# Preparing a mixture-of-experts stage inside the last attention steps, with loops written out

## What was changed

The split experts' weights get fixed places in a slab that during attention holds the attention's own weights and the q/k tile. In the last attention steps SyncE loads the raw weights of one expert at a time into other tiles that are no longer used (`stage`), and ScalarE and VectorE split them there. The tile table is made in the last attention step and the 16 padding stores follow it, still in the attention block. Padding rows are copied from an input in DRAM and no longer from a tile that was loaded first; the constant areas are copied in attention step 4, issued by ScalarE. The load of the second-layer weights (`w2e`) stays at the start of the expert block. Both hardware loops are written out.

```diff
@@ embedding block
-            for n in range(2 * NB + 1):
+            for n in range(NT):
                 body(n, n % NB, n // NB)
...
-            with eng.Fori(2, NT // NB - len(chunks) // NB) as i:
-                for k in range(NB):
-                    body(i * NB + 1 + k, (1 + k) % NB, i + (1 + k) // NB)
@@ attention block, all engines
-            for i in range(5):
-                step(i, i % 2, True, i >= 1, True, i >= 2, i >= 3)
-            with eng.Fori(2, STEPS // 2 - 1) as m:
-                step(m * 2 + 1, 1, True, True, True, True, True)
-                step(m * 2 + 2, 0, True, True, True, True, True)
-            for i in range(STEPS - 2, STEPS + 3):
-                step(i, i % 2, i < STEPS, i <= STEPS, i < STEPS - 1, i <= STEPS + 1, True)
+            for i in range(STEPS + 3):
+                step(i, i % 2, i < STEPS, 1 <= i <= STEPS, i < STEPS - 1, 2 <= i <= STEPS + 1, i >= 3)
@@ attention block, SyncE
+                if i == STEPS - 1:
+                    sp.wait_ge(front_free, STEPS * FRONT)
+                    load_experts(0)
+                    for t in range(TILES):
+                        sp.wait_ge(rel_out[t], 16 * STEPS)
+                    load_experts(1)
+                    sp.wait_ge(res_done, STEPS)
+                    load_experts(2)
+                    sp.wait_ge(lg_free, STEPS * TILES)
+                    load_experts(3)
+                if i == STEPS:
+                    sp.wait_ge(back_done, (STEPS - 1) * BACK + 6)
+                    for c in range(4, EXPERTS):
+                        sp.wait_ge(xw_done, c - 3)
+                        load_experts(c)
...
+            def load_experts(c):
+                for there, name in zip(stage[c], ("w13_a", "w13_b", "w13_t")):
+                    sp.dma_start(there, T[name][:, SHW + 384 * c:SHW + 384 * c + 384]).then_inc(we_in[c % 4], 16)
+
             program(sp, step)
+            sp.wait_ge(tab_done, 1)
+            for k in range(SE // 2):
+                row = sp.value_load(places.pad_row[0:1, k:k + 1], min_val=0, max_val=NSLOT * SLOT_ROWS - 128)
+                sp.dma_start(pay[bass.ds(row, 128), :], T["pads"][128 * (k % EXPERTS):128 * (k % EXPERTS) + 128, :]).then_inc(
+                    pad_out, 16)
             sp.wait_ge(out_st, 16 * STEPS)
             sp.wait_ge(scat, 16 * NSLOT * TILES * STEPS)
+            sp.wait_ge(static_out, 48)
+            sp.wait_ge(pad_out, 16 * SE)
@@ attention block, ScalarE (the other 8 padding stores follow its last step)
+                if i == 4:
+                    act.dma_start(out[ROUTED:, :], T["pads"][:, 0:D]).then_inc(static_out, 16)
+                    for slot in range(NSLOT):
+                        at = slot * SLOT_ROWS + EXPERTS * REGION
+                        act.dma_start(pay[at:at + EXPERTS * 128, :], T["pads"][EXPERTS * 128:, :]).then_inc(static_out, 16)
...
+                if i == STEPS:
+                    split(2)
+                    split(3)
...
+                if i == STEPS - 1:
+                    split(0)
+                    split(1)
+                if i == STEPS:
+                    for c in range(4, EXPERTS):
+                        split(c)
@@ attention block, VectorE (split(4), split(5) ahead of logits in step STEPS + 1; table() as in the kernel before)
+                if i in (STEPS, STEPS + 1):
+                    split(0 if i == STEPS else 6)
+                    split(1 if i == STEPS else 7)
                 if ra:
                     residual(r, u)
+                if i == STEPS:
+                    split(2)
+                    split(3)
+                if i == STEPS + 2:
+                    table()
@@ expert block
-            sp.dma_start(ends[:, :, :], T["ends"]).then_inc(ends_in, 16)
-            for k in range(2):
-                for r, name in zip(raw, ("w13_a", "w13_b", "w13_t")):
-                    sp.dma_start(r[:, half(k)], T[name][:, SHW + half(k).start:SHW + half(k).stop]).then_inc(raw_in[k], 16)
...
-            pe.wait_ge(tab_done, 1)
-            pe.wait_ge(xw_done, EXPERTS)
-            pe.wait_ge(ready, 3)
+            pe.wait_ge(w2_in, 16)
+            pe.wait_ge(ready, 2)
...
-            act.dma_start(pads[:, :, :], T["pads"]).then_inc(raw_in[0], 16)
-            act.dma_start(w2e[:, :], T["w2e"]).then_inc(raw_in[1], 16)
+            act.dma_start(w2e[:, :], T["w2e"]).then_inc(w2_in, 16)
```

More of the change, by code:

```diff
@@ L81, in end, with __init__, link @@
         assert self.k == self.per, (self.k, self.per)
+class Steps:
+    def __init__(self, eng, sem):
+        self.eng, self.sem, self.k = eng, sem, 0
+    def link(self, ins):
+        self.k += 1
+        ins.then_inc(self.sem, 1)
+        self.eng.wait_ge(self.sem, self.k)
 def names(ctx, nc):
@@ L91, with attention_weights @@
     pass
-def attention_weights(sb, ident):
+def attention_weights(sb, ident, places):
     p = Weights()
-    p.w_hi, p.w_lo, p.w_low = [sb(n, [128, QKV], F32R) for n in ("w_hi", "w_lo", "w_low")]
+    p.w_hi, p.w_lo, p.w_low = [places.at(n, [128, QKV], F32R, k * QKV) for k, n in enumerate(("w_hi", "w_lo", "w_low"))]
     p.l1_hi, p.l1_lo, p.l1_low = [sb(n, [128, DFF], F32R) for n in ("l1_hi", "l1_lo", "l1_low")]
@@ L100, in attention_weights @@
     p.lin2 = sb("lin2", [128, DFF // 128, D])
-    p.r_hi, p.r_lo, p.r_low = [sb(n, [128, HEADS * RELW], F32R) for n in ("r_hi", "r_lo", "r_low")]
+    p.r_hi, p.r_lo, p.r_low = [places.at(n, [128, HEADS * RELW], F32R, 3 * QKV + HEADS * RELW * k)
+                                for k, n in enumerate(("r_hi", "r_lo", "r_low"))]
     p.l1b, p.vecs = sb("l1b", [128, DFF // 128]), sb("vecs", [128, 5, D])
@@ L114, in routing_weights, with place_counts @@
     p.tokf = sb("m_tokf", [128, TILES])
-    p.loads = [(p.w2s, "w2s"), (p.lt4, "lt4"), (p.lt8, "lt8"), (p.gate_b, "gate_b"), (p.tokf, "tok")]
+    p.ends = sb("m_ends", [128, EXPERTS, EXPERTS])
+    p.loads = [(p.ends, "ends"), (p.w2s, "w2s"), (p.lt4, "lt4"), (p.lt8, "lt8"), (p.gate_b, "gate_b"), (p.tokf, "tok")]
     return p
-def place_counts(sb, ident):
+def place_counts(nc, sb, ident):
     p = Weights()
@@ L125, in place_counts @@
     p.tile_of = p.consts[:, 2 * SE + NSLOT:2 * SE + NSLOT + 1]
+    p.tab, p.pad_row = sb("m_tab", [128, 2 * NSLOT], I32), sb("m_pad_row", [128, SE], I32)
+    early = nc.sbuf_base
+    p.slab = sb("m_slab", [128, 3 * QKV + 3 * HEADS * RELW + 2 * HEADS * ROWS])
+    p.at = lambda n, shape, d, col: nc.alloc_sbuf_tensor_at(n, shape, d, offset=early + 4 * col)
+    p.we_hi, p.we_lo, p.we_low, p.we_tail = [p.at("m_we_" + n, [128, ECOL], F32R, k * ECOL) for k, n in enumerate(
+        ("hi", "lo", "low", "tail"))]
+    p.qk = p.at("qk", [128, 2, HEADS, ROWS], F32, 3 * QKV + 3 * HEADS * RELW)
+    turned = nc.sbuf_base
+    p.turned = sb("m_turned", [128, 4 * ROWS])
+    p.s_rows = [nc.alloc_sbuf_tensor_at(n, [128, ROWS], F32R, offset=turned + 4 * ROWS * k) for k, n in enumerate(
+        ("s_hi", "s_lo", "s_low", "s_tail"))]
+    p.raw_rows = nc.alloc_sbuf_tensor_at("m_raw_rows", [128, 4, ROWS], F32, offset=turned)
     return p
@@ L184, in tiles @@
                     early(n)
-            with eng.Fori(2, NT // NB - len(chunks) // NB) as i:
-                for k in range(NB):
-                    body(i * NB + 1 + k, (1 + k) % NB, i + (1 + k) // NB)
[L188 to L191, removed]
+                if late and n >= NT - len(chunks):
+                    late(n - NT + len(chunks))
         before = lambda n, k: isinstance(n, int) and n < k
@@ L455, in attention_phase @@
         x1b = sb("x1b", [128, TILES, D])
-        s_hi, s_lo, s_low, s_tail = [sb(n, [128, ROWS], F32R) for n in ("s_hi", "s_lo", "s_low", "s_tail")]
+        s_hi, s_lo, s_low, s_tail = places.s_rows
         x_hi, x_lo, x_low, x_tail = [sb(n, [128, ROWS], F32R) for n in ("x_hi", "x_lo", "x_low", "x_tail")]
-        qk = sb("qk", [128, 2, HEADS, ROWS])
+        qk = places.qk
         relp = sb("relp", [128, TILES, HEADS, REL])
@@ L494, in attention_phase @@
         base = places.base
+        nt, cnt, delta = [sb(n, [128, SE]) for n in ("t_nt", "t_cnt", "t_delta")]
+        upto = gt8[:, 0:NSLOT, :, :]
+        end, after, off = sb("t_end", [128, NSLOT, EXPERTS]), sb("t_after", [128, NSLOT, EXPERTS]), sb("t_off", [128, 2 * NSLOT])
+        third = lambda a, k=0: a[:, 384 * k:384 * k + 384]
+        pos_f, relp_f = [a[:, :, :, :].rearrange("p a b c -> p (a b c)") for a in (pos, relp)]
+        src_f, v_f, h_f = [a[:, :, :].rearrange("p a b -> p (a b)") for a in (src, v, h)]
+        stage = [tuple(places.raw_rows[:, k, :] for k in range(3)), tuple(third(relp_f, k) for k in range(3)),
+                 (third(src_f, 0), third(src_f, 1), places.raw_rows[:, 3, :]), (third(pos_f, 0), third(pos_f, 1), third(h_f)),
+                 tuple(third(v_f, k) for k in range(3)), tuple(third(v_f, k) for k in range(3, 6))]
+        stage += stage[0:2]
         raw = hT[:, :, :].rearrange("p c r -> p (c r)")
@@ L517, in attention_phase @@
```

(104 more changed lines are left out.)

## The computation

```
t  = layernorm(patches(concat(x, four shifted x)))      # 196 patches x 32 images
hs = concat(t @ W + b, txt)                              # 273 tokens of 32 positions
q, k, v = src @ w_q, src @ w_k, src @ w_v                # 8 heads of 96
p  = softmax(q k^T / sqrt(96) + relative_position(q, rel_emb))
x  = layer_norm(src + (p v) w_o);  x = layer_norm(x + relu(x lin1^T) lin2^T)
# routed part: 2 of 8 experts per token, chosen by group
h1 = einsum('td,edh->teh', x, W1) + B1
h3 = einsum('td,edh->teh', x, W3) + B3
g  = swiglu(h1 * h3)
ys = einsum('tei,eid->ted', g, W2) + B2
out = x + sum over chosen e of weight[e] * ys[e] + shared_ffn(x)
```

## Where the time went without the edit

| what | value |
|---|---|
| median of 3 runs | 1945.71 us (1942.61 to 1947.28) |
| the profiled execution's own time | 1948.29 us |
| its span | 1946.4 us |
| TensorE matmul busy | 1694.7 us, 87% of the span |
| TensorE weight load busy | 1580.2 us, 81% |
| VectorE busy | 1250.7 us, 64% |
| ScalarE busy | 937.4 us, 48% |
| GpSimd busy | 678.8 us, 35% |
| DMA queues q1, q0, q10 | 125.23, 33.33, 12.91 MB |

### One profiled run, no edit

The page is one execution under the profiler, slowest core; times in us unless marked ns, Lnnn a source line. Parts: engine busy times, 40 slices in busy tenths (PEclk is TensorE's granted clock), DMA queues, the critical chain, the costliest instruction groups (busy, mean ns, idle before and its releaser), DMA issues. The chain is left out here.

```text
span 1946.4 us, 39814 instructions
## 1 busy us (share of the span) xinstructions
PE 1694.7 (87%) x11985; PEld 1580.2 (81%) x11985; DVE 1250.7 (64%) x3749; ACT 937.4 (48%) x1912; POOL 678.8 (35%) x664
## 2 busy tenths in 40 slices
PE   7998599999999999999999999999975008898985
PEld 5997599999999999999999999999974006666664
DVE  5677356777777777777767777677774215555553
ACT  1334345555555555555555555555532115555553
POOL 0336111232233333223223333222333005777776
PEclk9999799999999999999999999999986559999998
DMA  7874321222222222122222222222201525766775
GB/s 273 243 218 135 81 49 37 56 72 72 72 60 64 67 68 68 46 64 73 72 63 63 68 68 64 57 59 66 66 29 45 219 92 100 113 112 106 116 112 67
DMA packets 200466, 174.08 MB, mean 89 GB/s; under 512 B 88103, under 2 KB 186889, under 8 KB 199689
## 3 DMA queue, kind: packets, MB, share of 16 engines
q1 hardware_dynamic: 159160, 125.23, 24.0%
q0 software_dynamic: 28512, 33.33, 10.1%
q10 hardware_dynamic: 12594, 12.91, 1.9%
HBM read 89.22 MB, written 70.52 MB: 82 GB/s over the span
## 5 line engine op out<-in xcount | busy, mean ns | idle before, releaser
L1575 POOL DMA_INDIRECT out<-m_ys,m_pl x152 | 236.9, 1559 | 187.9 <-ACT m_ys L1560 158.3
L845 ACT ACTIVATE qk<-fr 128x384 f32<-128x384 f32 x276 | 134.8, 490 | 163.7 <-PE fr L645 163.7
L985 POOL DMA_INDIRECT m_pay<-pz,idx x138 | 136.1, 986 | 142.0 <-issue 138.6
L964 POOL TENSOR_TENSOR rstd<-ve,mhalf 128x3 f32<-128x3 f32 x46 | 41.8, 909 | 386.3 <-DVE ve L1046 386.3
L1444 PE MATMUL m_pm<-ident,m_pl 128*128 128x128 f32 x304 | 49.1, 285 | 131.8 <-DMA m_pl<-m_pay 101.7
L1444 PEld LDWEIGHTS m_pm<-ident,m_pl 128*128 128x128 f32 x304 | 33.0, 144 | 151.7 <-DMA m_pl<-m_pay 101.5
L390 PE MATMUL acc<-wk,xb 128*128 128x194 f32 x784 | 146.3, 342 | 7.5 <-DMA xb<-in_xw 7.0
L695 PE MATMUL bk<-wo,o_hi 96*128 96x384 f32 x483 | 143.6, 360 | 0.0
L390 PEld LDWEIGHTS acc<-wk,xb 128*128 128x128 f32 x784 | 134.2, 197 | 8.2 <-DMA xb<-in_xw 7.2
L1253 DVE SCALAR_TENSOR_TENSOR logit<-lg,pos 32x256 f32<-32x256 f32 x276 | 115.8, 420 | 38.4 <-DMA pos<-rel_d 24.4
L682 PEld LDWEIGHTS bk<-bd,v 128*96 128x96 f32 x1104 | 129.3, 165 | 12.5 <-DVE bd L1077 6.3
(11 more groups left out here) (278 smaller groups left out, 4920.9 us busy)
## 6 DMA issues: line engine op xcount, KB each, us to landing
xb<-in_xw SPq DMA_DIRECT2D x49, 512.0 KB, 4.5
m_pl<-m_pay SPq DMA_DIRECT2D x152, 130.0 KB
rel_d<-relp SPq DMA_DIRECT2D x69, 252.0 KB
qk<-qk SPq DMA_DIRECT2D x276, 48.0 KB, 1.8
pos<-rel_d SPq DMA_DIRECT2D x69, 128.0 KB, 4.8
h<-hs SPq DMA_DIRECT2D x23, 288.0 KB, 3.8
hres<-hs SPq DMA_DIRECT2D x23, 288.0 KB, 3.2
out<-hres SPq DMA_DIRECT2D x23, 288.0 KB, 2.7
```

The costliest lines, as they stand in the source:

```text
L845: act.activation(out, inp, func, **kw).then_inc(front_free, 1)
L985: pool.indirect_dma_start(pay[:, :], bass.IndirectOffsetOnAxis(ap=idx[:, t, slot:slot + 1], axis=0), pz[:, u, t, :], None).then_inc(scat, 16)
L1575: pool.indirect_dma_start(out[:, :], bass.IndirectOffsetOnAxis(ap=pl[:, n % PL, IDX:IDX + 1].bitcast(U32), axis=0), ys[:, n % YS, :], None ...
```

## A guess before measuring

The prediction took TensorE as the bounding engine, idle 99.92 us ahead of the experts; gains of 29 (hole), 18 (attention loop) and 5 (embedding loop) less 7 (splits) and 4 (copies) gave 41 us, so 1905 us, range 1882 to 1924.

## On the chip

Faster: a run takes 2.5% less time than it did.

The changed kernel took 1897.97 us (median of 4 runs, 1894.75 to 1900.22) against 1946.49 us before (1942.61 to 1947.88): ratio 0.9753, 95% interval 0.9730 to 0.9775, or 48.5 us less.

A forecast was written before the change was run, and what follows sets the result against it.

The forecast's parts named there:

- the attention loop: Attention steps on TensorE: writing the loop out removes jumps back, eight iterations of 2.4 us, giving 18 us.
- the splits: Last attention steps: ScalarE 5.06 us and VectorE 6.67 us for half the experts, half in idle time; 7 us charged.
- the embedding loop: Embedding loop ahead of attention: writing it out may add 5 us of gain.
- The hole ahead of the experts: Between last attention step and first expert tile: TensorE waits for w2e, starts near 1576 instead of 1605, 29 us gained.
- The copies in step 4: Attention step 4: the padding copies placed there are charged 4 us.

## Review

### Why the prediction was right, and where it was off

The forecast was 1905 us, 41 us less, in a range of 1882 to 1924; it measured 1898, 48.5 less. Two causes of about equal size make up the outcome, each shown by itself. With the attention loop alone written out, the kernel took 1921.6 us, 23.8 less; with only the expert preparation moved, it took 1918.2 us, 27.2 less. The total came as near as it did partly by luck: the attention loop gave 6.5 us more than forecast and the splits cost some 7 us less, while the embedding loop gave nothing of its 5 us.

**The hole ahead of the experts: right in mechanism and size.** The prediction said that the expert block would start near 1525 on the old time axis, that TensorE would then wait for the load of w2e, 97 rows of 12,288 bytes that go through one DMA engine at 27 GB/s, and that it would start near 1576 instead of 1605, so that 29 us are gained. Moved by the 20.0 us that the attention block got faster, the measured figures are 1503.9 + 20.0 = 1523.9 for the load's issue and 1557.0 + 20.0 = 1577.0 for TensorE: 28.3 us gained. That it is one engine was an inference from a DMA share of 0.06. With the load cut into 96 rows and 1 row, the wait fell from 53.0 to 8.4 us and the changed kernel from 1898.0 to 1851.8 us, and the kernel before from 1945.4 to 1904.4. This agrees with the Trainium skill, page "DMA: Bandwidth & Descriptors", section "Why a DMA increments its semaphore by 16 and not by 1": the number of engines is the largest one up to 16 that divides the size of the slowest dimension on both sides of the transfer. The page has 16 for 96 partitions; for 97, a prime, its rule leaves 1.

**What the removed work was worth there.** The trace gives it term by term. The w2e load now lands 53.0 us after its issue instead of 67.6. That fits the raw loads and the 2 MB load of padding rows being gone from beside it, though no run separates them. The 19.6 us of splits and padding stores that stood behind its landing are gone. The table and the padding stores ahead of the block delay its issue by 5.9 us.

**The loops: right in mechanism, too small.** The step of the sum that failed in size is "eight iterations of 2.4 us give 18 us" for the attention loop. (Eight times 2.4 is 19.2, and a loop of eight iterations jumps back seven times.) It counted only the time in which TensorE had nothing to run. The seven jumps have 16.2 us of such time in all, about 2.3 each. But after one gap of 2.22 us the granted clock fell to 0.50 for about 3.5 us, and the matmuls in it took 0.53 us instead of 0.34, which costs another 1.7 us and is counted as busy. The clock fell so after five of the seven gaps; after the gaps of 1.90 and 2.08 us it stayed at 1.00, and those steps lost 2.0 and 2.2 us. The seven long steps take 394.8 us together, 26.0 more than seven of the 52.7 us steps of the changed kernel, so 9.8 us stand beside the 16.2 of the gaps. With the attention loop alone written out, 24.9 us went from the stretch of those steps.

**The embedding loop: wrong.** It was put at 5 us and gave none that can be seen: the first finished step is stored at 342.6 us in both kernels. Over all six kernels that were traced it is stored at 341.8 to 344.0 us with the embedding loop and at 340.5 and 342.6 without it, so a microsecond or two could hide in the scatter, and 5 could not. Its jumps do not show on TensorE: of its waits in the first 260 us, 1.0 us is put down to issue before and 1.1 after. Why they cost less there than in the attention loop was not tested.

**The splits in the last steps: charged 7 us, cost none that can be seen.** From the twentieth store to the last routing result it is 138.8 us in the changed kernel (1347.31 to 1486.13), 138.1 in the kernel before, and 138.8 in the kernel whose only edit is the written-out attention loop (1344.12 to 1482.87). Over all six kernels it is 138.1 to 138.8 us without the splits and 138.0 to 139.2 with them. Two windows near the end of the attention block show where they went; before:

```profile
1420.00:1450.00 30.00, 23.52 (x152) 22.53 (x150) 25.08 (x76) 8.21 (x17) 7.07 (x9) 0.89 0.11 34
1450.00:1490.00 40.00, 23.11 (x106) 22.07 (x106) 18.84 (x72) 12.01 (x22) 12.48 (x14) 0.70 0.08 28
```

after, 20 us earlier:

```profile
1400.00:1430.00 30.00, 22.90 (x147) 22.05 (x145) 25.11 (x77) 12.65 (x28) 7.09 (x9) 0.89 0.11 36
1430.00:1470.00 40.00, 24.18 (x107) 23.12 (x108) 27.56 (x87) 17.30 (x34) 12.05 (x13) 0.70 0.27 87
```

VectorE (third busy figure) does 8.7 us more in the 40 us window and ScalarE (fourth) 9.7 us more over both, while TensorE's total is about the same. They filled idle time of the two engines.

**The copies in step 4: charged 4 us, cost 3.7 in the changed kernel.** ScalarE spends 5.3 us issuing them (0.69, then 3.95 and 0.61), so it reads the next matmul's output late; TensorE waits 1.85 us, and the clock is 0.66 in the 5 us after:

```profile
399.51 3.95 ACTq L957 DMA_DIRECT2D m_pay<-in_pads  x1
404.74 0.52 PE L700 MATMUL fr<-s_hi,w_hi 128*128 128x384 f32 x1 [1.85 <-ACT qk L900]
405.00:410.00 5.00, 5.00 (x21) 5.00 (x21) 4.63 (x12) 1.93 (x5) 0.00 (x0) 0.66 1.11 370
```

It is the jump's pattern again, and again not every time: in the kernel with the loops put back and in the one with the w2e load cut in two, the same copies made TensorE wait 1.39 and 1.48 us, the clock stayed at 1.00, and the step was 1.6 and 1.7 us longer.

Summed with the measured terms: 28.3 + 24.5 - 3.7 - 0 = 49.1 us, where 24.5 is the 20.8 us of the stores with the 3.7 of step 4 added back. The stretch from the twentieth store to the last routing result was 0.8 us longer in this pair and the stretch behind the first expert transpose 0.5 shorter, which makes 48.8; the spans differ by 48.7.

### What to carry to other kernels

Ask of every load that an engine waits for how many DMA engines share it: a DMA share of 0.06 over tens of microseconds means one of sixteen, and here cutting 97 rows into 96 and 1 was worth as much as the whole change. Price a short stop of TensorE by the step time with and without it, not by the idle time alone, since the granted clock can fall after it, as it did after five of seven jumps here, and the slow matmuls look busy. Before charging moved work to the critical path, look at the idle time of its engine where it lands: here some 10 us on ScalarE and 13 us on VectorE in the pipeline's last steps cost nothing that stands clear of a scatter of about 1 us.

### What the runs showed of the hardware

- A jump back of the attention loop, whose body gives TensorE some 800 matmuls and as many weight loads, left TensorE without work for 1.9 to 2.9 us each time (16.2 us for seven). The jumps of the embedding loop left no such gap. The Trainium skill, page "Advanced Engine Details and Errata", section "Control Flow Timing", puts a compare-and-branch at about 108 ns; the measured gap is some twenty times that, and it is the one that counts here. The same page, section "ISA Cache", tells of an instruction cache of few and large lines; that a refill of it is the gap no run here shows.
- Written-out code did not fetch more. The instruction queues moved 1.93 + 0.67 = 2.60 MB before and 1.70 + 0.62 = 2.32 MB after, for 39814 and 36580 executed instructions.
- A short gap on TensorE was often, but not always, followed by some microseconds at the 1.2 GHz level. In the kernel before, the clock fell after gaps of 2.21 to 2.91 us and not after 1.90 and 2.08; in the changed kernel it fell after 1.85; in the kernel with the loops put back it fell after 1.88 and not after 1.91. So the length of the gap alone does not settle it here. In the case shown the slow stretch began about 1.5 us after work did, behind the gap of 1.85 us at once.
- A queue with a slow load ahead can hold up the engine that issues to it. In the kernel before, the store of zeros that follows the w2e load on ScalarE's queue took 21.2 us to issue, and 0.43 us once that load was spread over the engines.
